# Node numbers subtracted on TensorE for four steps at once, and waits per eight steps, in the last layer of a graph network

**Profiler page.** One profiled execution on the slowest core, in us unless ns is written; L12 is line 12 of the kernel. 1 busy time (PEld: TensorE's weight loads), 2 busy tenths in 40 slices (PEclk: granted clock), 3 DMA queues, 4 the chain that ended last, 5 costly groups with the idle time before them and its releaser, 6 DMA issues. The chain is left out here.

```text
span 3572.9 us, 39423 instructions
## 1 busy us (share of the span) xinstructions
PE 2342.1 (66%) x11274; PEld 1790.7 (50%) x11274; DVE 2360.0 (66%) x5432; ACT 1311.6 (37%) x3317; POOL 2512.6 (70%) x2563
## 2 busy tenths in 40 slices
PE   1894004666656888882776997996666654567776
PEld 0221003444445777662665665664555543566776
DVE  4997854777766666657995442336888873256777
ACT  0001222333322232321222332332333325699997
POOL 5777777777776777762887777776777776777740
PEclk9997555555557778885566998996555665678777
DMA  5102643455442222221323549543444436122221
GB/s 109 27 14 50 165 114 94 127 134 133 129 111 55 63 64 63 65 62 33 84 80 94 157 149 109 153 142 120 116 118 112 116 98 183 29 61 67 67 68 54
DMA packets 276744, 338.38 MB, mean 95 GB/s; under 512 B 66161, under 2 KB 162164, under 8 KB 276508
## 3 DMA queue, kind: packets, MB, share of 16 engines
q1 hardware_dynamic: 200946, 296.09, 27.2%
q0 software_dynamic: 75584, 39.74, 9.6%
HBM read 185.99 MB, written 150.00 MB: 94 GB/s over the span
## 5 line engine op out<-in xcount | busy, mean ns | idle before, releaser
L2328 PE MATMUL banks<-l_terms,l_hot 128*128 x2350 | 396.4, 348 | 194.3 <-POOLq L2272 92.0
L419 POOL DMA_INDIRECT dest_ring<-x,dst_index x392 | 405.6, 1035 | 155.4 <-issue 118.9
L2328 PEld LDWEIGHTS banks<-l_terms,l_hot 128*128 128x128 f32 x2350 | 384.3, 261 | 207.1 <-issue 207.1
L419 POOL DMA_INDIRECT l1a_ring<-table,table_index x392 | 393.0, 1003 | 135.0 <-issue 119.2
L419 POOL DMA_INDIRECT l2b_ring<-table2b,table_index x392 | 386.5, 986 | 130.7 <-issue 119.3
L419 POOL DMA_INDIRECT l_ring<-table,src_index x392 | 379.6, 968 | 126.1 <-issue 119.2
L2276 POOL DMA_INDIRECT l_terms<-table,table_index x392 | 370.7, 946 | 136.8 <-issue 108.9
L419 POOL DMA_INDIRECT l2a_ring<-table,table_index x392 | 373.0, 952 | 122.5 <-issue 118.0
L2295 ACT ACTIVATE l_squares<-l_count,l_targets 128x128 bf16<-128x128 f16 x1175 | 359.0, 387 | 8.3 <-DVEq L2348 3.5
L1183 PE MATMUL banks<-ident,l_n_rows 128*128 128x128 f32 x196 | 53.6, 430 | 259.0 <-ACT l_n_rows L1151 259.0
L2362 DVE TENSOR_REDUCE banks<-banks 128x256 f32<-128x512 f32 x98 | 68.1, 695 | 188.9 <-PE banks L2328 188.8
(11 more groups left out here) (402 smaller groups left out, 6478.8 us busy)
## 6 DMA issues: line engine op xcount, KB each, us to landing
table<-dest_table SPq DMA_DIRECT2D x49, 264.0 KB, 3.4
l_n_h<-table SPq DMA_DIRECT2D x49, 264.0 KB, 3.0
dest_xin<-x SPq DMA_DIRECT2D x49, 256.0 KB
l_n_x<-x SPq DMA_DIRECT2D x49, 256.0 KB
nodes_after<-l_n_x SPq DMA_DIRECT2D x49, 256.0 KB
table<-l_n_out SPq DMA_DIRECT2D x49, 256.0 KB, 2.9
l1a_attr<-edge_attr SPq DMA_DIRECT2D x49, 256.0 KB
edge_gaps<-l1a_gap SPq DMA_DIRECT2D x49, 256.0 KB
```

The lines of the kernel that those rows point to most:

```text
L419: pool.indirect_dma_start(out=ring[:, slot, q, :], out_offset=None, in_=table, in_offset=bass.IndirectOffsetOnAxis(ap=index[:, n * Q + q:n ...
L2328: last = pe.matmul(k.banks[:, bass.ds(out[n], PARTS * F)].rearrange("p (t f) -> p t f", t=PARTS), hot[:, b % HOTS, n, :], data, start=Fals ...
```

**Timings so far.**

| measure | value |
|---|---|
| median of three runs | 3579.12 us (3575.19 to 3585.49) |
| the profiled execution's own time | 3574.72 us |
| span of the profile | 3572.9 us |
| granted TensorE clock, mean of the span | 0.709 of full speed |
| PE busy | 2342.1 us (66%) |
| DVE busy | 2360.0 us (66%) |
| ACT busy | 1311.6 us (37%) |
| GpSimd (POOL) busy | 2512.6 us (70%) |

**Reference program.**

```python
loops = jnp.arange(n)
src_all, dst_all = concat([src, loops]), concat([dst, loops])
deg = segment_sum(ones_like(dst_all), dst_all, n)
inv_sqrt_deg = rsqrt(maximum(deg, 1))[:, None]
h = einsum('ni,oi->no', feature * inv_sqrt_deg, W)
agg = segment_sum(h[src_all], dst_all, n)
out = relu(agg * inv_sqrt_deg + bias)
x = x + out
```

**Patch.**

- The edges' targets stay as they were loaded (steps on partitions), limited to -1..128 and stored in bf16. For four steps PE makes a 128 x 512 array of differences in PSUM with two bf16 products: targets times repeated identity columns, then a matrix of ones times the negative node numbers.
- ACT squares 512 columns of PSUM in one instruction, two for each eight steps. The relu of eight steps stays.
- The differences take two PSUM banks, so the ring of node tiles shrinks from 32 to 24; the places are computed with a division by three in an earlier layer's plan.
- PE reads the two wait values, waits, and signals per eight steps instead of per 16. The offset lists are still loaded per 16. The transposes and copies of the targets at the start of the layer go.

```diff
+WINDOW = 24
+QUAD = 4
 FAR = 1.0e30
...
-    order.note(dve.tensor_scalar(plan.outs[:], plan.unit[:], WINDOW - 1, 7, ALU.bitwise_and, ALU.logical_shift_left))
+    order.note(dve.tensor_scalar(plan.outs[:], plan.unit[:], 7, None, ALU.logical_shift_left))
     order.settle(dve.tensor_scalar(plan.unit[:], plan.unit[:], UNIT.bit_length() - 1, None, ALU.arith_shift_right))
+    order.settle(dve.tensor_scalar(plan.place[:], plan.unit[:], 171.0, None, ALU.mult))
+    order.settle(dve.tensor_scalar(plan.place[:], plan.place[:], 9, None, ALU.arith_shift_right))
+    order.settle(dve.tensor_scalar(plan.place[:], plan.place[:], float(WINDOW * P), None, ALU.mult))
+    order.note(dve.tensor_tensor(plan.outs[:], plan.outs[:], plan.place[:], ALU.subtract))
...
-    order.settle(dve.tensor_scalar(plan.steps[:], plan.steps[:], STEP.bit_length() - 1, None, ALU.arith_shift_right))
+    order.settle(dve.tensor_scalar(plan.steps[:], plan.steps[:], UNIT.bit_length() - 1, None, ALU.arith_shift_right))
...
-        targets = sb("targets", [P, k.PLANS * P])
+        edges16 = sb("edges16", [P, k.PLANS, P], BF16)
+        ident16 = sb("ident16", [P, P], BF16)
+        minus_node = sb("minus_node", [P, QUAD, P], BF16)
+        ones16 = sb("ones16", [P, P], BF16)
+        apart = [k.bank[6], k.bank[7]]
...
@@ -2285,50 +2297,62 @@
                 act.wait_ge(*k.lists_loaded.at(8))
                 act.wait_ge(*k.prepared.at(1))
                 act.activation(node_isd[:], node_isd[:], ACT.Sqrt, bias=one[:], scale=1.0).then_inc(k.node_rooted.sem, 1)
-                act.wait_ge(*k.turned_used.at(1))
-                parts = -(-k.STEPS // UNIT)
-                for part in range(parts + 1):
-                    if part < parts:
+                for part in range(PARTS_OF_HOT + 1):
+                    if part < PARTS_OF_HOT:
                         if part >= 2:
                             act.wait_ge(*k.hot_half.at(part - 1))
-                        for n in range(part * UNIT, min((part + 1) * UNIT, k.STEPS)):
-                            last = act.activation(squares[:, n % STEP, :], count[:], ACT.Square, bias=targets[:, n:n + 1], scale=-1.0)
-                        last.then_inc(k.squared.sem, 1)
+                        for quad in range(part * UNIT // QUAD, min((part + 1) * UNIT // QUAD, QUADS)):
+                            act.wait_ge(*k.hot_made.at(quad + 1))
+                            at = slice(quad * QUAD % STEP, quad * QUAD % STEP + QUAD)
+                            act.activation(squares[:, at, :], apart[quad % 2].rearrange("p (s n) -> p s n", n=P), ACT.Square
+                                           ).then_inc(k.squared.sem, 1)
                     if part:
                         first, b = (part - 1) * UNIT, (part - 1) * UNIT // STEP
                         at = slice(first % STEP, first % STEP + min(UNIT, k.STEPS - first))
                         if b >= HOTS:
-                            act.wait_ge(*k.merged.at(b - HOTS + 1))
-                        act.wait_ge(*k.squared.at(part))
+                            act.wait_ge(*k.merged.at((b - HOTS + 1) * STEP // UNIT))
+                        act.wait_ge(*k.squared.at(min(part * UNIT // QUAD, QUADS)))
                         act.activation(hot[:, b % HOTS, at, :], squares[:, at, :], ACT.Relu, bias=one[:], scale=-1.0
                                        ).then_inc(k.hot_half.sem, 1)
 
...
             @block.tensor
             def _(pe):
                 pe.wait_ge(*k.lists_loaded.at(8))
-                for g in range(k.PLANS):
-                    last = pe.transpose(k.banks[:, g * P:(g + 1) * P], shifted[:, g * P:(g + 1) * P], k.ident[:])
-                last.then_inc(k.turned.sem, 1)
-                pe.wait_ge(*k.turned_used.at(1))
-                for bank in k.bank:
+                def apart_of(quad):
+
+                    at = quad * QUAD % P
+                    if quad >= 2:
+                        pe.wait_ge(*k.squared.at(quad - 1))
+                    pe.matmul(apart[quad % 2], edges16[:, quad * QUAD // P, :], spread(ident16[:, at:at + QUAD], QUAD, P),
+                              start=True, stop=False)
+                    pe.matmul(apart[quad % 2], ones16[:], minus_node[:], start=False, stop=True).then_inc(k.hot_made.sem, 1)
+
+                pe.wait_ge(*k.turned.at(1))
+                for bank in k.bank[0:WINDOW * P // LINE]:
                     pe.matmul(bank, zeros[:, 0:P], zeros[:], start=True, stop=True)
                 pe.sem_inc(k.drained.sem, WINDOW // UNIT)
+                quads = STEP // QUAD
+                for quad in range(2 * quads):
+                    apart_of(quad)
                 for b in range(k.BLOCKS):
                     steps = min(STEP, k.STEPS - b * STEP)
                     moving = load_list(pe, f"row{b}", rows[b:b + 1, 0:steps], (NC - 1) * WIDTH + SPAN - F)
                     out = load_list(pe, f"out{b}", outs[b:b + 1, 0:steps], (WINDOW - 1) * P)
-                    arrived = pe.value_load(chunk[b:b + 1, steps - 1:steps], min_val=1, max_val=NC)
-                    free = pe.value_load(unit[b:b + 1, steps - 1:steps], min_val=1, max_val=UNITS)
-                    pe.wait_ge(k.masked.sem, arrived)
-                    pe.wait_ge(k.arrived.sem, arrived)
-                    pe.wait_ge(k.drained.sem, free)
-                    pe.wait_ge(*k.hot_half.at(b * STEP // UNIT + -(-steps // UNIT)))
-                    for n in range(steps):
-                        data = terms[:, bass.ds(moving[n], WIDTH)].rearrange("p (t m) -> p t m", t=PARTS)[:, :, 0:F]
-                        last = pe.matmul(k.banks[:, bass.ds(out[n], PARTS * F)].rearrange("p (t f) -> p t f", t=PARTS),
-                                         hot[:, b % HOTS, n, :], data, start=False, stop=True,
-                                         skip_group_check=True)
-                    last.then_inc(k.merged.sem, 1)
+                    for first in range(0, steps, UNIT):
+                        part, end = (b * STEP + first) // UNIT, min(first + UNIT, steps)
+                        arrived = pe.value_load(chunk[b:b + 1, end - 1:end], min_val=1, max_val=NC)
+                        free = pe.value_load(unit[b:b + 1, end - 1:end], min_val=1, max_val=UNITS)
+                        pe.wait_ge(k.masked.sem, arrived)
+                        pe.wait_ge(k.arrived.sem, arrived)
+                        pe.wait_ge(k.drained.sem, free)
+                        pe.wait_ge(*k.hot_half.at(part + 1))
+                        for n in range(first, end):
+                            data = terms[:, bass.ds(moving[n], WIDTH)].rearrange("p (t m) -> p t m", t=PARTS)[:, :, 0:F]
+                            last = pe.matmul(k.banks[:, bass.ds(out[n], PARTS * F)].rearrange("p (t f) -> p t f", t=PARTS),
+                                             hot[:, b % HOTS, n, :], data, start=False, stop=True, skip_group_check=True)
+                        last.then_inc(k.merged.sem, 1)
+                        for quad in range((part + 4) * UNIT // QUAD, min((part + 5) * UNIT // QUAD, QUADS)):
+                            apart_of(quad)
...
                 dve.wait_ge(*k.lists_loaded.at(8))
+                order.note(dve.memset(minus_node[:], 0.0))
+                order.note(dve.memset(ones16[:], 1.0))
+                order.note(dve.tensor_copy(ident16[:], k.ident[:]))
+                order.settle(dve.tensor_scalar(edges16[:].rearrange("p g n -> p (g n)"), shifted, -1.0, float(P), ALU.max, ALU.min))
+                order.settle(dve.tensor_scalar(minus_node[0:1, :, :], count[0:1, :].unsqueeze(1).to_broadcast([1, QUAD, P]),
+                                               -1.0, None, ALU.mult))
+                dve.sem_inc(k.turned.sem, 1)
                 order.settle(dve.tensor_scalar(is_end[:], k.inv_sqrt_deg[:].rearrange("p c q -> p (c q)"), 0.0, None, ALU.is_gt))
-                dve.wait_ge(*k.turned.at(1))
-                for g in range(0, k.PLANS, 4):
-                    width = min(4, k.PLANS - g) * P
-                    order.settle(dve.tensor_copy(targets[:, g * P:g * P + width], k.bank[g // 4][:, 0:width]))
-                dve.sem_inc(k.turned_used.sem, 1)
                 for c in range(NC):
                     dve.wait_ge(*k.own_loaded[c % SLOTS].at(c // SLOTS + 1))
...
-                    done = dve.value_load(node_steps[u:u + 1, UNIT - 1:UNIT], min_val=1, max_val=k.BLOCKS)
+                    done = dve.value_load(node_steps[u:u + 1, UNIT - 1:UNIT], min_val=1, max_val=PARTS_OF_HOT)
                     dve.wait_ge(k.merged.sem, done)
```

More of the change, by code:

```diff
@@ L38 @@
 UNIT = 8
-WINDOW = 32
+WINDOW = 24
+QUAD = 4
 FAR = 1.0e30
@@ L303, in build @@
         k.hot_half = signal("hot_half")
+        k.hot_made = signal("hot_made")
         k.merged = signal("merged")
@@ L1756, in __init__ @@
         self.outs, self.chunk = sb("outs", [P, k.PLANS], I32), sb("chunk", [P, 2, k.PLANS], I32)
+        self.place = sb("place", [P, k.PLANS], I32)
```

(1 more changed line is left out.)

**Outcome.** Slower: a run takes 2.2% more time than it did.

The changed kernel takes 3658.15 us (3648.55 to 3662.32, 4 runs), the kernel before 3578.6 us in the same comparison. The ratio is 1.0216, with a 95% interval of 1.0191 to 1.0241. Its profiled execution has a span of 3656.9 us, 84.0 us over the 3572.9 us of before.

The account below looks back on a forecast made before the run. PE was to become the limit at 8.0 us per block against 7.03: 52 x 0.97 = 50 us, a few more for limiting earlier, 2 or 3 saved at the start; sum +50 us, 3628 us, range 3565 to 3690 us.

Parts of the forecast that it names:

- ACT freed, TensorE the new limit: Last layer after about 3190 us: ACT falls to about 4.3 us per block, PE takes over at 8.0 against 7.03 us.
- The gap at a block's start is TensorE's own loading: Between PE's blocks at full clock: 2.5 us held by nothing but issue, read as the loading of offsets.
- The size of a block: PE's block after the change: 7.3 to 7.6 us at full clock, 10.5 at low clock, 8.0 as a mostly full mixture.
- The full-clock sum: PE's block at full clock: eight products 1.8 us, waits and reads 0.5 us, partly hidden under issue, 7.3 to 7.6 us.
- The few microseconds: Last layer: PE becomes the limit some 40 us earlier than ACT did, costing a few us more.
- The reads of wait values: PE's added waits and register reads in each block, estimated at 0.5 us.
- the finer waits: Waits per eight steps, named with the smaller ring: matter little, as DVE is busy 67.76 of 100 us.
- The other side: PE stays at full clock, issue overlaps products: 6.4 us per block, 3544 us; chance of faster by over 0.3% is 0.22.

**Why the prediction held, and what in it was off.**

**The main cause.** ScalarE (ACT) set the pace before, with 7.1 us per block of 16 steps. The change freed it, and TensorE (PE), whose instruction stream already needed 6.3 us per block at full clock, now sets the pace with 8.65 us. Both kernels had done 20 of 74 blocks at 3190 us of the span, and the other 54 took 383 us before and 467 us after: 84 us, all of the difference between the spans. The changed kernel took 3658.15 us against 3578.6 us.

Two parts of the change lengthened TensorE's block. A second pair of register reads with its waits took 1.50 us of its sequencer, the part that runs its instruction stream. And the eight bf16 products came with a wait for ScalarE's squares that stands ahead of the next block's loads of offsets, so these loads start late; this is read from the traces. Undone alone or together, against the kernel before on the same chip: without the products the kernel took 40.2 us more instead of 79.6; with the products kept and the second reads undone 87.1 us more, no gain; with both gone 16.4 us more. So the products with their wait are worth about 70 us, and the reads cost nothing that can be measured beside them.

**ACT freed, TensorE the new limit: right.** The prediction read from the blocks in which TensorE caught up before the change (6.3 us at full clock, 7.3 us at the low one) that it was hardly faster than ACT's 7.03 us, and took the gain on ACT as worthless. ACT's busy time in 100 us fell from 99.05 to 48.10 us and the kernel became slower.

**The gap at a block's start is TensorE's own loading: right, but not the whole of it.** The prediction took the 2.5 us before a block as the loading of offsets. The trace shows the loads: two lists of 16 offsets, 1.13 and 1.14 us each, and two single values of 0.3 us each with their handling and waits, together about 4 us of the sequencer, of which about 2 us find the array still busy. The profile names ACT's relu as the releaser, but at 3314.1 us ACT had made 71 relus and TensorE needed the 69th. What did hold TensorE is ACT's square: in 38 of 53 blocks the loads of offsets began within 0.12 us of the end of one. With 16 of the 32 offsets no longer loaded, the gap fell from 2.1 to about 1 us and the kernel took 3550.98 us, about 105 us less than the changed kernel. Its blocks started 6.46 us apart at a clock of 1.00, against 7.84 us for a block at full clock and 8.65 us as the mean in the changed kernel. Of the first difference 1.1 us is the gap; the second is blocks partly at the low clock that it no longer had.

**The size of a block: right at full clock by luck, too small on the mean.** The prediction put 7.3 to 7.6 us for a block at full clock, 10.5 us at the low one and 8.0 us as the mean, and so 50 us for some 52 blocks. Measured are 7.84 us for a block at full clock, 9.44 us for a mixed one, and 8.65 us as the mean. The full-clock sum came near through two terms that were off in opposite ways. It gave the eight products 1.8 us of the array's time, less what hides; but without them a block at full clock still took 7.63 us, and half their columns or half their number saved nothing. It gave the reads and waits 0.5 us, and they took 1.50 us. The 6.3 us of before and these 1.50 us make 7.8 us without any product. The rest of the miss stands in the other blocks, where the first edge products run at the low clock (2.7 us for a half of a block instead of 2.0), ACT's squares come later, and the loads of offsets wait for them. As an estimate, 54 blocks of 7.84 us would be 423 us, 40 us over before, so about half of the 84 us was lost there. The few microseconds that the prediction added because TensorE becomes the limit earlier were not there either: at 3190 us the kernels were level.

**The reads of wait values: underrated, and not additive.** The prediction called the finer waits of little matter. Waits, reads and signals per eight steps, alone in the kernel before, cost it 36 us (3612.48 against 3576.29 us). With the halves kept and the two values read once per block that kernel took 3562.27 us, 9.1 us under the kernel before on its chip, so the second pair of reads with its waits is worth about 45 us, 0.84 us per block. Beside the products the same pair cost nothing: the time that the sequencer saved by not reading it spent waiting for ACT's square, in 51 of 53 blocks of that run. Two costs lie in the same stretch: taking away the reads shows nothing, taking away the products shows about 40 us, taking away both about 70 us.

**Why less work on TensorE gave nothing back.** Products of half the columns: 3667.72 us. Half as many products: 3668.02 us. Both keep the wait for ACT's squares, and in both the loads of offsets began right behind the end of a square in 39 of 53 blocks. TensorE was busy 71.37 and 73.92 of 100 us in them and 73.98 us in the changed kernel, and its granted clock was 0.80 in both against 0.89, a larger share of 1.2 GHz beside 2.4 GHz. In the run with half the columns at full clock a block lasted 7.95 us against 7.84 us, the array idle for longer at its start. The Trainium skill ("TensorE: Matmul & The Clock Gate", section "What's actually happening") says that the low clock is the idle state and that activity releases the engine from it; these rows agree in direction, with less array work per block at the lower clock.

The same page of the Trainium skill (section "Wait — 56ns, not 53.3ns?") gives 426.7 ns between the starts of 512-column products at the low clock and 215.7 ns at the high one. The timeline agrees, with 0.43 and 0.21 to 0.22 us.

**The other side.** The prediction's strongest opposite was that continuous work holds TensorE at full clock and issue overlaps the products. Neither came true in the changed kernel; the run with one offset list less is the one that shows the clock part: its gaps were about 1 us and its clock 1.00.

**What stays open.** The wait for ACT's squares is read from the times in the traces and from the order of the program; no run moved it, for instance behind the loads of offsets, so its share of the 70 us is not shown by itself. Why the clock was lower with half of the bf16 work is not shown. The smaller ring was not tried alone. In the changed kernel it cost nothing that the waits show (1.1 us); in the run without products and second reads TensorE stood some 29 us waiting for cleared places.

**What to carry to other kernels.**

Before work moves from the engine that sets the pace, take the pace of the engine that receives it from blocks in which it was catching up, gaps included: here 6.3 to 7.3 us against 7.03 us said that there was no room. Count the register loads of an engine's sequencer as work of that engine, since a pair of reads with its waits took 1.50 us and 16 offsets 1.1 us. Put a wait for another engine behind such loads and not ahead of them, as far as the order allows; here the loads stood behind ACT's square in most blocks, which is an inference for other kernels and was not tried. Where two costs fill the same stretch, undo each alone and both together, or the smaller one looks free; and where the profile names a releaser again and again, count its instructions against the ones that need them.

**What the runs showed of the hardware.**

- The granted clock of TensorE from 3200 to 3300 us of each span: 1.00 with gaps of about 1 us in a block of 6.5 us, 0.89 with about 2.1 us in 8.65 us, 0.80 with half the bf16 columns or half their number, 0.73 without bf16 products but with the second reads. In the two runs with half of the bf16 work the time stayed and the clock was lower. The kernel before had 0.81 there and 0.74 from 3400 to 3500 us, at the same work, so a difference of 0.07 can stand within one run.
- The passes of the float32 product started 0.11 us apart at full clock and 0.21 us apart at the low one: 3.81 us for the 32 passes of a block at full clock, 6.64 us for one mostly at the low clock.
- Loading 16 offsets into registers held TensorE's sequencer for 1.1 us (median 1132 and 1144 ns of 74 each), one value for 0.3 us (308 and 304 ns). Two single values with their handling and waits took 1.50 us. The gap of 2.1 us at a block's start was 0.95 us without one of the two lists.
- A wait for a semaphore ahead of a product held back the register loads behind it too: they began 0.05 us after the end of ACT's square in most blocks, while the array still had products to run (in the run with the values read once, at 3322.48 us, with the array busy to about 3324.3 us).
